# Gates of an expert layer: a DMA round trip through device memory in place of a spread matmul

### Which function is being tuned?

```python
logits = x @ router_weight.T
scores = jax.nn.sigmoid(logits)
_, top_idx = jax.lax.top_k(scores + expert_bias[None, :], K)
top_scores = jnp.take_along_axis(scores, top_idx, axis=1)
probs = top_scores / (jnp.sum(top_scores, axis=-1, keepdims=True) + 1e-20)
...
valid = pos < CAP
...
hmid = jax.nn.gelu(jnp.einsum('ech,ehf->ecf', xs, w1), approximate=True)
y = jnp.einsum('ecf,efh->ech', hmid, w2).reshape(E * CAP, h)
pair_w = jnp.where(valid, probs.reshape(-1)[order], 0.0)
y_pair = y[jnp.minimum(slot, E * CAP - 1)] * pair_w[:, None]
out = jnp.zeros((t, h), x.dtype).at[token_of].add(y_pair)
shared = jax.nn.gelu(x @ sw1.T, approximate=True) @ sw2.T
return (out + shared).reshape(b, s, h)
```

### What does the change do?

The transposed gates of a half (64 experts x 512 tokens) are copied to SBUF, stored to a tensor in device memory, and for each gated step two DMAs read one row each back, repeated over 64 partitions, into one of four buffers `GB`. VectorE multiplies by `GB` in place of the PSUM bank. The spread matmul, its matrix (built by four ScalarE copies), the second copy of the gates and their low part go away. GpSimd sets `gateT` to zero at the start.

```diff
-        GG = sb("gates_tok", [P, 4, 2 * E0])
+        GG = sb("gates_tok", [P, 4, E0])
...
-        H1, at = carve(E0 * HID0, 2, 512)
+        NG = 4
+        GB, at = carve(0, NG, 512)
+        H1, at = carve(at, 2, 512)
+        gates_rows, at = carve(at, B * T)
+        gates_dram = nc.dram_tensor("gates_dram", (E0, B * T), F32).ap()
...
+            for i in range(2 * GATED1):
+                hf, m = divmod(i, GATED1)
+                t = slice(hf * HALF, (hf + 1) * HALF)
+                if m == 0:
+
+                    sp.wait_ge(sig["gT_set"], hf + 1)
+                    sp.dma_start(gates_dram[:, t], gates_rows[0:E0, t]).then_inc(gates_out_, 16)
+                    sp.wait_ge(gates_out_, 16 * (hf + 1))
+                if i >= NG:
+                    sp.wait_ge(sig["hg"], i - NG + 1)
+                for j in range(2):
+                    row = gates_dram[2 * m + j:2 * m + j + 1, t]
+                    sp.dma_start(GB[j * E0:(j + 1) * E0, i % NG, :], row.broadcast_to([E0, HALF]))\
+                        .then_inc(gates_in[i % NG], 16)
...
+            nc.gpsimd.memset(gT[:].bitcast(F32), 0.0)
...
-                    m = tr(bank(GT1[hf])[:, j * P:(j + 1) * P], GG[:, j, :], ident)
+                    m = tr(bank(GT1[hf])[0:E0, j * P:(j + 1) * P], GG[:, j, :], ident)
...
-                pe.wait_ge(sig["spread_set"], len(CUT1) - 1)
...
-                        if m == SHARED1:
-                            pe.wait_ge(sig["gT_set"], hf + 1)
...
-                        if i >= OPEN1:
-
-                            if i >= OPEN1 + 2:
-                                pe.wait_ge(sig["hg"], i - OPEN1 - 1)
-                            g = m - SHARED1
-                            mm(bank(4 + i % 2), spread64[:, g * P:(g + 1) * P], gT[:, t], start=True, stop=True)\
-                                .then_inc(sig["mG"], 1)
...
-            def spread(k):
-
-                a = E0 // 4
-                if k == 0:
-                    act.wait_ge(load["attn"], 16)
-                copy(spread64[:].rearrange("p (e d) -> p e d", d=HID0)[:, k * a:(k + 1) * a, :],
-                     w("half64")[:, k * a:(k + 1) * a].unsqueeze(2).broadcast_to([P, a, HID0]))\
-                    .then_inc(sig["spread_set"], 1)
...
-                    spread(b)
...
-                    link(stt(g[:, :, 0, :], pos, float(CAP0), wts[:], ALU.is_lt, ALU.mult))
-                    cp(g[:, :, 1, :], g[:, :, 0, :]).then_inc(sig["gg_set"], 1)
+                    stt(GG[:], pos, float(CAP0), wts[:], ALU.is_lt, ALU.mult).then_inc(sig["gg_set"], 1)
...
-                g = gT[:, hf * HALF:(hf + 1) * HALF]
-                link(cp(g, PS[:, GT1[hf], :]))
-                tt(g[64:128, :], PS[64:128, GT1[hf], :], g[64:128, :].bitcast(F32), ALU.subtract)\
-                    .then_inc(sig["gT_set"], 1)
+                g = gates_rows[:, hf * HALF:(hf + 1) * HALF]
+                cp(g[0:E0, :], PS[0:E0, GT1[hf], :]).then_inc(sig["gT_set"], 1)
...
-                    dve.wait_ge(sig["mG"], i - OPEN1 + 1)
-                    tt(Hg[:, i % 2, :], H1[:, i % 2, :], PS[:, 4 + i % 2, :], ALU.mult).then_inc(sig["hg"], 1)
+                    n = i - OPEN1
+                    dve.wait_ge(gates_in[n % NG], 32 * (n // NG + 1))
+                    tt(Hg[:, i % 2, :], H1[:, i % 2, :], GB[:, n % NG, :], ALU.mult).then_inc(sig["hg"], 1)
```

More of the change, by code:

```diff
@@ L34 @@
               ("headmask", H), ("gain", 8)],
-    "attn": [("wp0", C), ("router0", E0), ("ebias0", E0), ("earlier", P), ("half64", E0), ("ctx2", B * 2 * KEYS),
+    "attn": [("wp0", C), ("router0", E0), ("ebias0", E0), ("earlier", P), ("ctx2", B * 2 * KEYS),
              ("wq2", C), ("wk2", C), ("wv2", C), ("wo2", C), ("wq4", C), ("wk4", C), ("wv4", C), ("wo4", C),
@@ L170, in flamingo_blocks @@
         REGION = 5800
-        with nc.sbuf_tensor("spread64", [P, E0 * HID0], F32R) as early:
-            spread64 = early
         region = sb("region", [P, REGION])
@@ L224, in flamingo_blocks @@
         load_ints = sem("load_ints")
+        gates_out_ = sem("gates_stored")
+        gates_in = [sem(f"gates_in{k}") for k in range(NG)]
         stored = sem("stored")
-        names = """consts half_set gain_set spread_set rows_set ints_cast dve_step pool_step
+        names = """consts half_set gain_set rows_set ints_cast dve_step pool_step
             ln_var ln_rstd ln_h ln_T hT hT_hi hT_lo w_hi w_lo h_hi h_lo out_ready resid
@@ L230, in flamingo_blocks @@
             o_tok pv_out oT_mm oT_set q_mm q_set sc_mm sc_max sc_less sc_sub sc_exp sc_sum sc_norm PT_mm PT_set pv_mm
-            r1_mm r1_exp sel_set pos_mm gg_set ggT_mm gT_set mA mG h1 hg hg_used acc_evac
+            r1_mm r1_exp sel_set pos_mm gg_set ggT_mm gT_set mA h1 hg hg_used acc_evac
             ss_set ss_pw l3_mm l3_sub l3_exp g3_set g3T_mm g3T_set bc_mm xe_set xe_hi xe_lo xe_used w3_hi w3_lo qk_set vT_set v3_mm v3_set
@@ L243, in flamingo_blocks @@
         SHARED1 = SH0 // P
+        GATED1 = E0 * HID0 // P
         OPEN1 = 2 * SHARED1
@@ L1549, in weigh @@
                         dve.wait_ge(sig["ggT_mm"], hf)
-                    g = GG[:].rearrange("p j (k e) -> p j k e", k=2)
                     pos = PS[:, hf, 256:512].rearrange("p (j e) -> p j e", j=4)
-                    link(stt(g[:, :, 0, :], pos, float(CAP0), wts[:], ALU.is_lt, ALU.mult))
-                    cp(g[:, :, 1, :], g[:, :, 0, :]).then_inc(sig["gg_set"], 1)
+                    stt(GG[:], pos, float(CAP0), wts[:], ALU.is_lt, ALU.mult).then_inc(sig["gg_set"], 1)
             def gates_out(hf):
                 dve.wait_ge(sig["ggT_mm"], hf + 1)
-                g = gT[:, hf * HALF:(hf + 1) * HALF]
-                link(cp(g, PS[:, GT1[hf], :]))
-                tt(g[64:128, :], PS[64:128, GT1[hf], :], g[64:128, :].bitcast(F32), ALU.subtract)\
-                    .then_inc(sig["gT_set"], 1)
+                g = gates_rows[:, hf * HALF:(hf + 1) * HALF]
+                cp(g[0:E0, :], PS[0:E0, GT1[hf], :]).then_inc(sig["gT_set"], 1)
             def setup_mix():
@@ L1918, in layout @@
         "router0": f["L0_ffn_router_weight"].T, "ebias0": rows(f["L0_ffn_expert_bias"]),
-        "earlier": (p[:, None] < p).astype(np.float32), "half64": (p[:, None] % E0 == np.arange(E0)).astype(np.float32),
+        "earlier": (p[:, None] < p).astype(np.float32),
         "wq2": f["L1_xattn_w_q"].T, "wk2": f["L1_xattn_w_k"].T, "wv2": f["L1_xattn_w_v"].T, "wo2": f["L1_xattn_w_o"].T,
```

### Where does the old version spend its time?

The page is one execution under the profiler, slowest core; times in us unless marked ns, Lnnn a source line. Parts: engine busy times, 40 slices in busy tenths (PEclk is TensorE's granted clock), DMA queues, the critical chain, the costliest instruction groups (busy, mean ns, idle before and its releaser), DMA issues.

```text
span 546.7 us, 6977 instructions
## 1 busy us (share of the span) xinstructions
PE 455.0 (83%) x2352; PEld 360.1 (66%) x2352; DVE 333.9 (61%) x829; ACT 242.2 (44%) x507; POOL 241.5 (44%) x196
## 2 busy tenths in 40 slices
PE   3765279999999979992799893997998889869787
PEld 2644168888878747781587672894776579737586
DVE  5787829554484466856444558577774630479963
ACT  1474136666667647520235333013554258434451
POOL 1197927677777830411387549014441000125430
PEclk9697659999999999955599997698999799989999
DMA  8500000000000073000000000002000000000001
GB/s 352 208 1 0 0 2 1 1 1 0 2 0 2 1 314 150 1 1 1 0 1 1 1 2 0 0 7 102 0 1 0 2 0 1 1 0 1 2 0 40
DMA packets 2195, 16.39 MB, mean 30 GB/s; under 512 B 368, under 2 KB 1008, under 8 KB 1264
## 3 DMA queue, kind: packets, MB, share of 16 engines
q1 hardware_dynamic: 2160, 15.94, 7.3%
HBM read 15.42 MB, written 0.52 MB: 29 GB/s over the span
## 4 chain that ended last, share of the span: by engine, by line
PE 45%; POOL 21%; DVE 20%; issue 9%; ACT 3%; DMA 1%; POOLq 0%; DVEq 0%; ACTq 0%
POOL rounded_scores L409 10%; POOL rounded_probsT L409 5%; PE banks L727 4%; PE banks L764 4%; PE banks L914 3%; PE banks L865 3%; PE banks L867 3%; PE banks L866 3%; PE banks L734 3%; DVE smax L1637 2%; DVE ln_h L1413 2%; DVE ln_stats L1397 2%; PE banks L957 2%; PE banks L965 2%; DVE in_first L1431 1%
## 5 line engine op out<-in xcount | busy, mean ns | idle before, releaser
L361 POOL TENSOR_TENSOR ln_rstd<-ln_var_eps,half_neg 128x2 f32<-128x2 f32 x32 | 22.6, 706 | 148.2 <-DVE ln_var_eps L1402 148.0
L1587 DVE TENSOR_TENSOR scores<-region,banks 128x512 f32<-128x512 f32 x64 | 43.8, 687 | 49.7 <-POOL rounded_scores L409 21.6
L1273 ACT ACTIVATE region<-banks 128x512 f32<-128x512 f32 x68 | 40.7, 598 | 52.1 <-PE banks L658 39.4
L409 POOL TENSOR_TENSOR rounded_scores<-scores,rounded_probsT 128x512 fp32r<-128x512 f32 x43 | 55.8, 1297 | 17.6 <-ACT rounded_probsT L1280 17.6
L1208 ACT ACTIVATE scores<-scores 128x512 f32<-128x512 f32 x48 | 30.3, 631 | 56.4 <-DVE scores L1638 33.2
L734 PEld LDWEIGHTS banks<-in_first,scores 128*128 128x128 f32 x192 | 23.9, 145 | 33.8 <-issue 14.3
L1280 ACT CAST rounded_probsT<-scores 128x512 fp32r<-128x512 f32 x64 | 39.3, 613 | 5.1 <-DVE scores L1587 5.0
L1431 DVE SCALAR_TENSOR_TENSOR in_first<-banks,tanh_gain,in_first 128x256 f32<-128x256 f32 x32 | 15.2, 476 | 42.0 <-PE banks L985 30.7
L1301 ACT CAST rounded_probsT<-scores 128x512 fp32r<-128x512 f32 x32 | 19.8, 620 | 43.3 <-PE banks L867 26.4
L734 PE MATMUL banks<-in_first,scores 128*128 128x128 f32 x192 | 30.4, 282 | 9.9 <-ACT scores L1208 5.5
L656 PE MATMUL banks<-rounded_probsT,rounded_w_high 128*128 128x512 f32 x68 | 27.8, 409 | 11.1 <-POOL rounded_probsT L409 10.7
(11 more groups left out here) (288 smaller groups left out, 1238.9 us busy)
## 6 DMA issues: line engine op xcount, KB each, us to landing
in_moe0a<-p_moe0a SPq DMA_DIRECT2D x1, 2176.0 KB, 12.0
in_moe0b<-p_moe0b SPq DMA_DIRECT2D x1, 2176.0 KB, 17.5
w_high<-p_mixw SPq DMA_DIRECT2D x1, 2080.0 KB, 8.0
in_moe0a<-p_moe2a SPq DMA_DIRECT2D x1, 2048.0 KB, 12.5
in_moe0b<-p_moe2b SPq DMA_DIRECT2D x1, 2048.0 KB, 17.8
w_high<-p_gqa SPq DMA_DIRECT2D x1, 1408.0 KB, 6.5
in_first<-p_first SPq DMA_DIRECT2D x1, 1228.0 KB, 5.4
in_attn<-p_attn SPq DMA_DIRECT2D x1, 993.0 KB, 7.3
```

Of the source, the lines that this page charges most:

```text
L409: tt(Hlo[i % 3], mid[:, i % 2, :], Hhi[i % 3].bitcast(F32), ALU.subtract).then_inc(sig["h_lo"], 1)
L1273: A(H1[:, i % 2, :], PS[:, 6 + i % 2, :], ACT.Gelu_apprx_tanh).then_inc(sig["h1"], 1)
L1587: tt(Hg[:, i % 2, :], H1[:, i % 2, :], PS[:, 4 + i % 2, :], ALU.mult).then_inc(sig["hg"], 1)
```

### What were the times without the change?

| what | value |
| --- | --- |
| time, median of three runs | 548.21 us (548.14 to 548.52) |
| the profiled execution: time, span | 548.45 us, 546.7 us |
| gated steps: start of the first and of the last VectorE multiply | 78.4 us, 189.5 us |
| VectorE multiply (L1587), 64 of them: shortest, median, longest | 674, 689, 691 ns |
| from 118 to 150 us: PE, DVE, ACT, POOL busy, of 32.00 us | 32.00, 14.58, 22.07, 25.10 us |
| granted clock of TensorE, 60 to 100 us, then 100 to 215 us | 0.74, then 1.00 |
| DMA moved from 118 to 150 us | 1 GB/s |

### What was predicted before the run?

TensorE bounds the gated steps before; afterwards multiply and GpSimd's subtraction exclude each other. +15 us for steps, about +2 other VectorE work, +1 gate DMAs, -1.5 ScalarE copies: +16.5 us, 565 us predicted, range 554 to 579.

### Did it help?

New time over old: 1.033, so slower.

The changed kernel takes 567.25 us (median; 548.17 for the kernel before, run beside it), a ratio of 1.033 with a 95% interval of 1.029 to 1.037. The profiled execution took 566.9 us with a span of 565.1 us. One disturbed execution of 582 us is left out of the ratio.

A forecast was written before the change was run, and what follows sets the result against it.

The forecast's parts named there:

- other VectorE work: Gated steps of the first expert layer: other VectorE work crowded into the same gaps adds about 2 us.
- The cause it named: Gated steps: VectorE's multiply with both inputs in SBUF and GpSimd's subtraction exclude each other, +0.28 us a step.
- One sign that the prediction drew from there: Trace before, 128x256 weighting product beside GpSimd: the next GpSimd operation starts only when the product is done.
- The step: Gated steps: GpSimd's 1.30 us plus about 0.55 to 0.60, with hand-over some 1.90 us, against 1.62 before.
- The count: First expert layer: about 55 of 64 gated steps ran at 1.62 us; +0.28 each gives +15 us.
- The gates by DMA: Gate store and load: 2.3 us each, exposed for the first half, about +1 us net; later loads stay hidden.
- the round trip: First half's gate store and load, less 1.4 us of copies and about 2 us of overlapped work: about +1 us.
- ScalarE's copies: Spread copies leave ScalarE's queue; two lay on the chain at 0.94 us: -1.5 us.
- The matmul saved: Gated steps: one of seven matmuls goes, so TensorE alone would need about 1.39 us of 1.62.
- The prediction's way to a faster kernel: Gated steps: multiply not held up, TensorE's 1.39 us sets the step, -12.6 us, about 535 us; faster 0.10.
- a worse case: A lower granted clock once TensorE has gaps, worse than the forecast; no size or separate chance given.

### Why was the prediction right?

It forecast 565 us (554 to 579), slower; measured were 567.25 us against 548.17. That the number came so close is in part luck: of the span, the gated steps grew by 13.4 us where +17 was forecast (steps and other VectorE work), and the rest of the program behind them by 5.1 where nothing was.

**The cause it named is the main cause, shown from both sides.** The changed multiply reads both its inputs from SBUF while GpSimd's subtraction reads SBUF, and one waits for the other. With the kernel before changed in nothing but this operand (a constant SBUF buffer in place of the PSUM bank, spread matmul kept, no gate DMA) the ratio was 1.038 (1.031 to 1.045), as bad as the whole change at 1.033 (1.029 to 1.037). With the whole change but gelu's output in PSUM, so that one input came from there, the kernel took 542.93 us, 1.4% less than before (ratio 0.986, 0.981 to 0.992). The Trainium skill, page "SBUF — State Buffer", section "Who interferes with whom", states this as a rule: a VectorE instruction with two SBUF inputs contends with a GpSimd instruction that reads SBUF, whoever issues first holds the port for its whole instruction, and with at most one SBUF input, outside the modes that use two ports, there is no contention. The traces agree: 1.70 us for a multiply that came second, 1.71 in place of 1.29 us for a subtraction that came second, and at most 693 ns for every multiply with an input in PSUM. The wait is a little shorter than the rule has it: a held multiply ends 0.55 us after the subtraction, though it takes 0.69 us alone. Two inputs in SBUF by themselves cost nothing: free multiplies of that kind take 0.68 us. It could be read from the trace before: a 128x256 product of two SBUF tiles took 0.87 us beside GpSimd and 0.42 alone. One sign that the prediction drew from there was misread: the next GpSimd operation did not wait for that product. It started 0.05 us before the product's end (92.06 against 92.11 us), released by ScalarE's rounding.

**The step: right in size, by luck, and wrong in its path.** Forecast were 1.90 us, as 1.30 of GpSimd plus 0.55 to 0.60 of multiply, in turn in every step. Measured were 3.81 us for two steps, 1.905 each, but not by turns: only every second multiply was held. In such a pair GpSimd does two subtractions back to back (2.52 us), then idles 1.29 us for the end of the held multiply (0.55), the rounding on ScalarE (0.63) and the hand-overs. The other multiply falls into this idle time and is free. The 28 us that VectorE is busier (71.7 against 43.8) thus became 13.4 us of time.

**The count: too high.** Forecast were +15 us for 55 steps that ran at 1.62 us, and +2 for other VectorE work. The stage grew by 13.4 us, from 111.1 to 124.5. Before, only 32 of the 63 distances from one multiply to the next were 1.61 or 1.62 us, and the mean was 111.1 / 63 = 1.76; after, the mean is 1.98. The first ten steps, slow already (21.0 us before), took only 0.8 us more.

**The gates by DMA: hidden within the steps, as forecast, and a little dearer at the start.** Loads of 128 KB land in 2.9 us, against the 2.3 assumed; VectorE waited for them twice, at the start. With 120 of the 128 loads taken away the stage was 124.6 us in place of 124.5. At the start +1 us was forecast for the round trip and -1.5 for ScalarE's copies, -0.5 together. From the computing of the gates to the first multiply it took 8.1 us, 6.2 before, so the round trip cost 1.9. The gates were computed 2.0 us earlier (70.18 against 72.19 us), and the first multiply starts at 78.3 us, 78.4 before. In the two kernels with one input in PSUM and with eight loads only, which have the same instructions up to the gates, the gates were computed just 0.3 us earlier (71.87 us) and the first multiply came at 79.8 us. What the missing copies are worth (0.3 or 2.0 us) is therefore not shown.

**The matmul saved: real, and drowned.** With the spread matmul alone removed the gated steps took 102.7 us instead of 111.1, a gain of 8.4 us. The prediction's way to a faster kernel, TensorE's six matmuls alone setting 55 steps (55 x 0.23 = 12.6 us), was too large: two steps take 2.8 us (1.41 each, where 1.39 was reckoned for six matmuls), and only about half of the steps had run at 1.62 us before. With the multiply held, little of the gain is left: with all seven matmuls and both inputs in SBUF the gated steps took 126.8 us, only 2.3 more than in the changed kernel.

**Missed: 5 us behind the stage.** From the start of the last multiply on the span grew from 357.2 to 362.3 us, where nothing was changed. About 1 us is the last multiply itself (1.70 against 0.69 us). For the rest the trace shows TensorE's granted clock at 0.79 from 204 to 228 us, where it was 1.00 over nearly the same work before, and VectorE loses its time by the end of this stretch: 5.2 us behind after 20 us, and no more after that. The prediction named a lower clock only as a worse case once TensorE has gaps, and in the stage itself, where the gaps are, it was 0.84 from 78 to 100 us (0.93 before) and 1.00 from 100 us on. Kernels with the clock at 1.00 behind the stage had 357.2 and 358.3 us from the last multiply on, those with a dip there 360.0 to 364.1, also the one with only the spread matmul gone. So a dip comes without held multiplies too. It isn't all of the difference in the other kernels: the one without the spread matmul had made up for its dip later and lost 2.8 us in all only through a lower clock near the end of the program. Why the clock falls in one kernel and not in another stays open and was not tried.

### What carries over to other kernels?

Before an operand of VectorE moves from PSUM to SBUF, see whether GpSimd reads SBUF at the same time, and look in the trace for pairs that already collide: here such a product took 0.87 us beside GpSimd and 0.42 alone. A step saved on the fullest engine is worth only what the next loop leaves; follow the dependent chain, for a held operation delays everything behind it (here rounding and the next subtraction), and a pattern over two steps may form. If the operand has to lie in SBUF, put the other one into a free PSUM bank: one operand moved turned +3.3% into -1.4%.

### What did the runs show that was not expected?

- A multiply that comes second isn't held for all its work: it ends 0.55 us after GpSimd, though it takes 0.69 us alone. One that comes first delays GpSimd from 1.29 to 1.71 us.
- Steady traffic of 138 GB/s through 128 DMAs, each repeating one 2 KB row over 64 partitions, changed nothing in the engines' pace: the step is 1.905 us with it and without it.
- With one multiply input in PSUM, steps of 1.41 us still leave time for two loads each; VectorE waited for DMA three times, 8.9 us in sum (6.1 of it before the first multiply, the rest at the start of the second half), and the stage came within 0.2 us of the one without loads and without the spread matmul (102.9 against 102.7).
